# Another order of the side work in the attention phase of a two-layer transformer kernel

## Chip, cores and metric

One core of a Trainium2 chip runs the whole program. The metric is the time on the device in microseconds (us). Of the kernel before there are three timed runs: 962.37, 962.73 (the median) and 963.6 us.

## What is computed

The input is 2048 tokens of width 256 in float32. Two layers follow each other, each with attention, a residual and a LayerNorm, then a feed-forward part, a residual and a LayerNorm. The change lies in the attention of the second layer alone:

```python
q, k, v = (hidden @ w.T).reshape(B, 64, 32, 8) ...          # 32 heads of width 8
scores = einsum('bhqd,bhkd->bhqk', q, k) / sqrt(8) + rel_bias   # the kernel works on blocks of 256 tokens
attn   = softmax(scores, axis=-1)
ctx    = einsum('bhqk,bhkd->bhqd', attn, v)
x      = layernorm(x + ctx @ wo.T)
```

The shape that the kernel runs is 8 sequences of 256 tokens.

## The kernel before

The program is written out by hand for each engine (TensorE is PE, ScalarE is ACT, VectorE is DVE, GpSimd is POOL, SyncE is SP), with semaphores between them; each engine runs its list strictly in the written order. `phase2` is the attention of the second layer. It makes 8 passes, one for a sequence, and each pass has 32 slots, one for a head `h`. The passes overlap: while pass `i` works on its heads, the same slots carry what pass `i-1` still owes (its output) and what pass `i+1` needs ahead (its projections). This is called the side work below.

The work of every slot, called the head work:

- PE, in even slots, `scores(i, h)`: the score matmuls of heads h and h+1 (L956), into two of three PSUM banks. Which bank a head has comes from `SCORE_BANKS`, indexed by the head's number counted over all passes, modulo 3. It waits until the earlier users of both banks are read (`biased_ready`).
- DVE, `least(i, h)`: adds the bias to the scores and takes the row minimum (L2031, two halves), and writes the result into one of 7 buffers.
- ACT, `exponential(i, h)`: two exponentials (L1486).
- PE, `turn(i, h - 4)`: four transposes (L968) of the head four slots back. It waits for that head's exponential and for the `take` of the head two before it, whose bank it writes.
- ACT or DVE, `take`: copies the transposed head out of PSUM. ACT has 6 heads of 8 (L1496, in slot h+4), DVE 2 of 8 (L2041, in slot h+5).
- PE, `mix`, in slots 1, 5, 9, ...: the products of four heads with v (L985). Quad 0 of a pass is mixed in its slot 9, quads 6 and 7 of the pass before in slots 1 and 5. The first one waits for `vp_ready`, which ACT's `place_v` sets.

The side work, each item in the slot that the tables `PE2`, `ACT2` and `DVE2` (L78 to L82) give; on each engine it comes after the head work of that slot, so on PE after `turn` and `mix`, and ahead of the next slot's `scores`:

- `heads` n = 0 to 3: PE turns a quarter of q and k (L676), q first, after waiting that the copies of the quarter before are done; ACT copies q (`q_heads`, L1246), DVE copies k (`k_heads`, L1723). Quarters 0 and 1 of the next pass lie in slots 26 and 30 (27 and 31 on ACT and DVE), quarters 2 and 3 in slots 2 and 5 of the pass itself (3 and 5 on ACT and DVE).
- `x_turn` (PE, L641, slot 6), waiting for the last `q_heads` and `k_heads`; then `x_hi` (ACT, L1242) and `x_lo` (DVE, L1693).
- `v` (PE, 12 matmuls of 256 columns, slot 10), `qk` for two halves (PE, 6 matmuls of 512 columns each, slots 14 and 18), all by `product3` (L445 to L447); behind them `stage_v` (ACT, L1251), `hi_parts` (ACT, L1268, four instructions), `lo_parts` (DVE, L1716, four). They share one PSUM bank, as do `x_turn` and the k part of `heads`. `place_v` (ACT, L1260) puts v in place for `mix`.
- `outputs` (DVE, L2049), `c_turn` (PE, L691) and `context` (DVE, L1701, L1704), four times; `ct_turn` (PE, L699), `context_hi` (ACT, L1272), `context_lo` (DVE, L1708), `project` (PE, 12 matmuls, slot 22), then `add` (L1667), `statistics` (L1674, L1677) and `norm` (L1688) on DVE.

POOL and SP prepare weights for the last phase alongside, and store and load the rows of x.

Of the kernel before, what the change touches and what calls it, by code (L numbers as in the profile page):

```python
# [30 lines left out]
P = 128  # L31
T = 2048
E = 256
S = 256
# [7 lines left out]
H2, D2 = 32, 8  # L42
# [32 lines left out]

PE2 = dict(heads=(26, 30, 2, 5), x_turn=6, qk=(14, 18), c_turn=(8, 10, 12, 15), ct_turn=17, v=10,  # L78
           project=22)
ACT2 = dict(heads=(27, 31, 3, 5), place_v=5, x_hi=6, context_hi=19, hi_parts=(14, 18), stage_v=11)  # L80
DVE2 = dict(heads=(27, 31, 3, 5), outputs=(15, 23, 31, 6), x_lo=8, context=(9, 11, 13, 16),
            context_lo=21, add=24, statistics=27, norm=29, lo_parts=(16, 20))  # L82
TURN_LAG = 4

ACT_TAKES_EVEN = (0, 4)
SCORE_BANKS = (0, 1, 5)
# [6 lines left out]
def program(nc, x, rope, ln, aw0, wu1, aw2, rel, wu3, router, sel, out):  # L93
    with ExitStack() as ctx:
# [46 lines left out]
        ps = ctx.enter_context(nc.psum_tensor("ps", [P, NBANK, 512], F32))  # L141
# [12 lines left out]
        QT = cut(RT, 0, [8, S])  # L154
        KTT = cut(RT, 2048, [8, S])
# [171 lines left out]
        xt_ready = sems("xt_ready")  # L327
# [305 lines left out]
        def _(pe):  # L633
# [305 lines left out]
            def phase2():  # L939

                pe.wait_ge(ffn_step, 3 * iterations[1] - 2)
                pe.wait_ge(filled, 16 * FILLS)
                n = iterations[2]

                def scores(i, h, first):

                    if h % 8 == 0:
                        heads_out(2, i, h // 8 + 1)
                    if h >= 2 or not first:

                        pe.wait_ge(biased_ready, H2 * i + h - 1)
                    for t in range(2):
                        for n in (h, h + 1):
                            j, g = n % 4, n // 4
                            r = slice(32 * j, 32 * j + 32)
                            m = pe.matmul(ps[:, SCORE_BANKS[(H2 * i + n) % 3], S * t:S * (t + 1)], QT[r, g, P * t:P * (t + 1)], KTT[r, g, :],  # L956
                                          start=True, stop=True, tile_position=(32 * j, 0))
                            if t:
                                m.then_inc(score_ready[2], 1)

                def turn(i, h, first):

                    pe.wait_ge(prob_ready, H2 * i + h + 1)
                    if h >= 2 or not first:
                        taken(pe, i, h - 2)
                    for kt in range(2):
                        for t in range(2):
                            m = pe.transpose(ps[:, 2 + h % 2, S * kt + P * t:S * kt + P * (t + 1)],  # L968
                                             prob(H2 * i + h)[:, t, P * kt:P * (kt + 1)], ident[:])
                    m.then_inc(probT_turned, 1)  # L970

                def mix(i, quad, first):

                    if quad == 0:
                        pe.wait_ge(vp_ready[2], i + 1)
                    if quad % 2 == 0 and (quad or not first):

                        pe.wait_ge(o_copied[2], 4 * i + quad // 2)
                    taken(pe, i, 4 * quad + 2)
                    taken(pe, i, 4 * quad + 3)  # L980
                    for kt in range(2):
                        for j in range(4):
                            h = 4 * quad + j
                            at = (D2 + 1) * h
                            m = pe.matmul(ps[32 * j:32 * j + 32, MIX_BANK, S * (quad % 2):S * (quad % 2 + 1)],  # L985
                                          vp[:, kt, at:at + 32], probT(h)[:, kt, :], start=kt == 0, stop=kt == 1,
                                          skip_group_check=True, tile_position=(0, 32 * j))
                    m.then_inc(mixed2, 1)

                def one(i, first, left):  # L990

                    for h in range(H2):
                        if h % 2 == 0:
                            scores(i, h, first)
                        if h >= TURN_LAG or not first:
                            turn(i, h - TURN_LAG, first)
                        if h % 4 == 1 and (h >= 9 or not first):
                            mix(i if h >= 9 else i - 1, (h - 9) // 4 % 8, first)
                        if h in PE2["heads"][2:]:
                            heads(2, i, 2 + PE2["heads"][2:].index(h))  # L1000
                        if h == PE2["x_turn"]:
                            heads_out(2, i, 4)
                            if left:
                                x_turn(2, i + 1)
                        if h == PE2["qk"][0] and left:
                            pe.wait_ge(v_staged[2], i + 2)
                            qk(2, i + 1, 0)
                        if h in PE2["c_turn"] and not first:
                            c_turn(2, i - 1, PE2["c_turn"].index(h), 8)
                        if h == PE2["qk"][1] and left:  # L1010

                            pe.wait_ge(split_ready[2], 4 * (i + 1) + 2)
                            qk(2, i + 1, 1)
                        if h == PE2["ct_turn"] and not first:
                            ct_turn(2, i - 1)
                        if h == PE2["v"] and left:
                            pe.wait_ge(xt_ready[2], i + 2)
                            v(2, i + 1)
                        if h == PE2["project"] and not first:
                            project(2, i - 1)  # L1020
                        if h == PE2["heads"][0] and left:

                            pe.wait_ge(split_ready[2], 4 * (i + 1) + 4)
                            if not first:
                                pe.wait_ge(out_step[2], OUT_STEPS[2] * (i - 1) + 5)
                            heads(2, i + 1, 0)
                        if h == PE2["heads"][1] and left:
                            heads(2, i + 1, 1)

                passes(n, one)  # L1030

                pe.wait_ge(out_step[2], OUT_STEPS[2] * (n - 2) + 5)
                pe.wait_ge(xt_loaded[3], 16)
                for k in range(KT):
                    for t in range(4):
                        m = pe.transpose(ps[:, 6 + k, P * t:P * (t + 1)], xt_in_f[:, t, P * k:P * (k + 1)], ident[:])
                    m.then_inc(xt_turned[3], 1)
                for h in range(H2 - TURN_LAG, H2):
                    turn(n - 1, h, False)
                    if h == H2 - 3:  # L1040
                        mix(n - 1, H2 // 4 - 2, False)
                mix(n - 1, H2 // 4 - 1, False)
                for c in range(4):
                    c_turn(2, n - 1, c, 8, True)
# [606 lines left out]
        def _(dve):  # L1651
# [366 lines left out]
            def phase2():  # L2018
# [3 lines left out]
                def least(i, h, first):  # L2022

                    dve.wait_ge(score_ready[2], H2 * i + h + 1)
                    if h >= PROBS or not first:

                        dve.wait_ge(probT_turned, H2 * i + h - PROBS + 1)
                    apart(dve)
                    for t in range(2):
                        k = 2 * (h % 8) + t  # L2030
                        m = dve.tensor_tensor_reduce(prob(H2 * i + h)[:, t, :], ps[:, SCORE_BANKS[(H2 * i + h) % 3], S * t:S * (t + 1)],  # L2031
                                                     nbv[:, t, :], 1.0, -FMIN, ALU.add, ALU.min, mneg[:, k:k + 1])
                    m.then_inc(biased_ready, 1)

# [16 lines left out]
                def one(i, first, left):  # L2051
                    for h in range(H2):
# [19 lines left out]
                        if not first:  # L2072
                            if h in DVE2["context"]:
                                context(2, i - 1, DVE2["context"].index(h), D2)
                            if h == DVE2["context_lo"]:
                                context_lo(2, i - 1)
                            if h == DVE2["add"]:
                                dve.wait_ge(y_ready[2], i)
                                add(2, i - 1, 2, xr_a, (B_Y[2],))
                            if h == DVE2["statistics"]:  # L2080
                                statistics(2, i - 1, 2, xr_a)
                            if h == DVE2["norm"]:
                                norm(2, i - 1, 2, xr_a, xo_a)
# [513 lines left out]
```

## Time and profile before

| | us |
|---|---|
| median of the runs (3) | 962.73 |
| the profiled execution's own time | 962.37 |
| its span, first to last instruction | 960.3 |
| PE busy in the span | 878.3 (91%) |
| DVE busy | 705.5 (73%) |
| ACT busy | 690.4 (72%) |
| POOL busy | 261.8 (27%) |

```profile
## 2 busy tenths in 40 slices
PE   4768899999999999999999999999998999899995
DVE  6887878978875557889898989897987463365447
ACT  2778857768676337999999999999997133366646
PEclk9998999999999998999999999999999799999998
```

Each digit is the busy share of a fortieth of the span (24 us), in tenths. The attention of the second layer runs from slice 16 to slice 30 (366 to 735 us): there ACT and PE both show 9 in nearly every slice, and DVE 8 or 9. Behind it comes the mixture of experts. A busy PE is not PE at its peak, since the ends of pipelined matmuls are modelled.

### The profile page before, as it was taken

The numbers are of one execution on the slowest core, as the hardware profiler recorded it, in microseconds if no ns is written. First come the engines' busy times: TensorE is split into PE (matmuls) and PEld (weight loads), VectorE is DVE, ScalarE is ACT, GpSimd is POOL, SyncE is SP. The second block draws the span as 40 slices with busy tenths as digits, with TensorE's granted clock in tenths as the row PEclk, the third lists the DMA queues.
The fourth block names the chain that finished last, engine by engine and source line by source line (L and its number), as shares of the span: only waits on it lengthen the run. The fifth ranks groups of instructions, "written<-read, shape, count | busy, mean of one in ns | idle before, by whom it ended". The sixth has DMA issues, their size and how long they took to land.

```text
span 960.3 us, 21104 instructions
## 1 busy us (share of the span) xinstructions
PE 878.3 (91%) x7200; PEld 716.1 (75%) x7200; DVE 705.5 (73%) x2130; ACT 690.4 (72%) x1538; POOL 261.8 (27%) x360
## 2 busy tenths in 40 slices
PE   4768899999999999999999999999998999899995
PEld 2547788788878897677767677767666988788884
DVE  6887878978875557889898989897987463365447
ACT  2778857768676337999999999999997133366646
POOL 0345632323343121101111112020202356344422
PEclk9998999999999998999999999999999799999998
DMA  6203022010010101010202020201013112244434
GB/s 199 67 1 102 10 78 73 29 33 13 13 44 13 40 27 50 21 28 1 69 2 69 9 61 9 60 10 49 18 57 117 38 50 86 81 112 121 113 137 176
DMA packets 54761, 54.87 MB, mean 57 GB/s; under 512 B 17953, under 2 KB 48929, under 8 KB 54658
## 3 DMA queue, kind: packets, MB, share of 16 engines
q1 hardware_dynamic: 51250, 44.18, 15.6%
q0 software_dynamic: 3408, 9.34, 2.9%
q8 instruction: 61, 1.00, 0.4%
q14 instruction: 42, 0.34, 0.1%
HBM read 32.85 MB, written 20.65 MB: 56 GB/s over the span
## 4 chain that ended last, share of the span: by engine, by line
PE 49%; DVE 18%; ACT 18%; issue 8%; POOL 4%; DMA 3%; DVEq 0%; SPq 0%; ACTq 0%; POOLq 0%
PE ps L445 10%; PE ps L446 8%; PE ps L447 8%; PE ps L968 5%; ACT G L1486 4%; ACT G L1496 3%; ACT wu_rows L1486 3%; POOL xs L2494 3%; PE ps L985 3%; PE ps L956 3%; PE ps L676 2%; PE ps L691 2%; DVE G L2031 2%; PE ps L749 2%; ACT RT L1246 1%
## 5 line engine op out<-in xcount | busy, mean ns | idle before, releaser
L1486 ACT ACTIVATE G<-G,small 128x256 f32<-128x256 f32 x296 | 133.4, 515 | 7.0 <-DVE small L2031 7.0
L445 PE MATMUL ps<-WU 128*128 128x256 f32 x384 | 116.9, 304 | 17.3 <-DVE wu_rows L1853 6.7
L2031 DVE CUSTOM_DVE_ANT_0 G<-ps,nb 128x256 f32<-128x256 f32 x296 | 111.5, 420 | 20.6 <-PE ps L956 17.8
L1496 ACT COPY G<-ps 128x512 f32<-128x512 f32 x192 | 113.2, 590 | 9.5 <-PE ps L968 9.5
L2393 POOL TENSOR_SCALAR_AFFINE_SELECT G<-G 128x256 f32<-128x256 f32 x128 | 76.2, 619 | 146.2 <-ACT G L1331 146.1
L446 PE MATMUL ps<-WU 128*128 128x256 f32 x384 | 108.4, 282 | 0.0
L447 PE MATMUL ps<-WU 128*128 128x256 f32 x384 | 108.3, 282 | 0.0
L1486 ACT ACTIVATE wu_rows<-wu_rows,small 128x256 f32<-128x256 f32 x216 | 98.0, 516 | 3.4 <-DVE small L2031 3.4
L968 PE MATMUL ps<-ident,G 128*128 128x128 f32 x592 | 92.6, 283 | 4.6 <-ACT G L1496 3.3
L2031 DVE CUSTOM_DVE_ANT_0 wu_rows<-ps,nb 128x256 f32<-128x256 f32 x216 | 81.7, 419 | 14.6 <-PE ps L956 13.4
L445 PEld LDWEIGHTS ps<-WU 128*128 128x128 f32 x384 | 72.7, 189 | 25.7 <-DVE WU L1859 9.2
L2360 POOL TENSOR_SCALAR small<-small 128x2 f32<-128x2 f32 x16 | 7.1, 442 | 287.7 <-DVE small L1677 287.7
L968 PEld LDWEIGHTS ps<-ident,G 128*128 128x128 f32 x592 | 65.1, 142 | 20.3 <-issue 8.9
L1331 ACT ACTIVATE G<-ps 128x768 f32<-128x768 f32 x64 | 52.3, 817 | 36.9 <-PE ps L732 33.0
L676 PE MATMUL ps<-ident,RT 128*128 128x128 f32 x512 | 71.8, 285 | 3.4 <-DVE G L1704 1.6
L446 PEld LDWEIGHTS ps<-WU 128*128 128x128 f32 x384 | 73.1, 190 | 0.4
L447 PEld LDWEIGHTS ps<-WU 128*128 128x128 f32 x384 | 73.0, 190 | 0.0
L968 PE MATMUL ps<-ident,wu_rows 128*128 128x128 f32 x432 | 67.6, 281 | 4.3 <-ACT G L1496 3.9
L985 PE MATMUL ps<-G 128*32 128x256 f32 x1024 | 68.6, 385 | 0.8 <-ACT G L1496 0.8
L676 PEld LDWEIGHTS ps<-ident,RT 128*128 128x128 f32 x512 | 59.7, 146 | 11.6 <-issue 5.0
L956 PE MATMUL ps<-RT 32*128 32x256 f32 x512 | 64.7, 330 | 3.6 <-DVE small L2031 2.8
L956 PEld LDWEIGHTS ps<-RT 32*128 32x128 f32 x512 | 38.3, 185 | 38.1 <-issue 21.7
(251 smaller groups left out, 2368.9 us busy)
## 6 DMA issues: line engine op xcount, KB each, us to landing
xs<-G SPq DMA_DIRECT2D x8, 645.0 KB, 6.7
G<-xs SPq DMA_DIRECT2D x39, 128.0 KB
G<-x SPq DMA_DIRECT2D x17, 256.0 KB, 3.5
G<-in_x SPq DMA_DIRECT2D x16, 256.0 KB, 2.9
wu_rows<-yy SPq DMA_DIRECT2D x8, 512.0 KB, 7.1
x<-G SPq DMA_DIRECT2D x15, 256.0 KB, 3.1
wu_rows<-in_wu SPq DMA_DIRECT2D x8, 384.0 KB, 5.4
wraw<-in_wu SPq DMA_DIRECT2D x8, 256.0 KB, 2.8
```

Of the source, the lines that this page charges most:

```text
L445: pe.matmul(o, lh, rh, start=start, stop=False, skip_group_check=True)
L446: pe.matmul(o, lh, rl, start=False, stop=False, skip_group_check=True)
L447: return pe.matmul(o, ll, rh, start=False, stop=stop, skip_group_check=True)
L676: m = pe.transpose(ps[:, bank, S * g + P * t:S * g + P * (t + 1)], w[:, t, 2 * n + g, :], ident[:])
L956: m = pe.matmul(ps[:, SCORE_BANKS[(H2 * i + n) % 3], S * t:S * (t + 1)], QT[r, g, P * t:P * (t + 1)], KTT[r, g, :], start=True, stop=True, ...
L968: m = pe.transpose(ps[:, 2 + h % 2, S * kt + P * t:S * kt + P * (t + 1)], prob(H2 * i + h)[:, t, P * kt:P * (kt + 1)], ident[:])
L985: m = pe.matmul(ps[32 * j:32 * j + 32, MIX_BANK, S * (quad % 2):S * (quad % 2 + 1)], vp[:, kt, at:at + 32], probT(h)[:, kt, :], start=kt = ...
L1331: act.square(U(p), ps[:, b:b + 2, 0:384]).then_inc(squared, 1)
L1486: m = act.activation(p, p, ACT.Exp, scale=-1.0, bias=mneg[:, k:k + 1])
L1496: act.copy(probT(h), halves(2 + h % 2)).then_inc(probT_act, 1)
L2031: m = dve.tensor_tensor_reduce(prob(H2 * i + h)[:, t, :], ps[:, SCORE_BANKS[(H2 * i + h) % 3], S * t:S * (t + 1)], nbv[:, t, :], 1.0, -FMI ...
L2393: m = pool.affine_select(out=u, in_=u, compare_op=ALU.is_ge, fill=0.0, base=0, pattern=[[0, 2], [1, P]], channel_multiplier=-1)
```

## The change

Items of side work move to other slots, `statistics` loses its own slot and follows `add`, and two waits of PE trade places so that each stands where its item now is. The bank of a head is taken from its number within the pass, and so the first `scores` of a pass waits until head 31 of the pass before is read, where it waited for head 30.

```diff
-PE2 = dict(heads=(26, 30, 2, 5), x_turn=6, qk=(14, 18), c_turn=(8, 10, 12, 15), ct_turn=17, v=10,
+PE2 = dict(heads=(26, 30, 2, 4), x_turn=6, qk=(9, 15), c_turn=(8, 10, 12, 14), ct_turn=17, v=21,
            project=22)
-ACT2 = dict(heads=(27, 31, 3, 5), place_v=5, x_hi=6, context_hi=19, hi_parts=(14, 18), stage_v=11)
-DVE2 = dict(heads=(27, 31, 3, 5), outputs=(15, 23, 31, 6), x_lo=8, context=(9, 11, 13, 16),
-            context_lo=21, add=24, statistics=27, norm=29, lo_parts=(16, 20))
+ACT2 = dict(heads=(27, 31, 3, 5), place_v=7, x_hi=6, context_hi=18, hi_parts=(10, 16), stage_v=22)
+DVE2 = dict(heads=(27, 31, 3, 5), outputs=(15, 23, 31, 6), x_lo=8, context=(9, 11, 13, 15),
+            context_lo=20, add=24, norm=28, lo_parts=(12, 19))
...
-                        pe.wait_ge(biased_ready, H2 * i + h - 1)
+                        pe.wait_ge(biased_ready, H2 * i + max(h - 1, 0))
...
-                            m = pe.matmul(ps[:, SCORE_BANKS[(H2 * i + n) % 3], S * t:S * (t + 1)], ...
+                            m = pe.matmul(ps[:, SCORE_BANKS[n % 3], S * t:S * (t + 1)], ...
...
                         if h == PE2["qk"][0] and left:
-                            pe.wait_ge(v_staged[2], i + 2)
+                            pe.wait_ge(xt_ready[2], i + 2)
                             qk(2, i + 1, 0)
...
                         if h == PE2["v"] and left:
-                            pe.wait_ge(xt_ready[2], i + 2)
+
+                            pe.wait_ge(split_ready[2], 4 * (i + 1) + 4)
                             v(2, i + 1)
...
                         if h == PE2["heads"][0] and left:
 
-                            pe.wait_ge(split_ready[2], 4 * (i + 1) + 4)
+                            pe.wait_ge(v_staged[2], i + 2)
...
-                        m = dve.tensor_tensor_reduce(prob(H2 * i + h)[:, t, :], ps[:, SCORE_BANKS[(H2 * i + h) % 3], ...
+                        m = dve.tensor_tensor_reduce(prob(H2 * i + h)[:, t, :], ps[:, SCORE_BANKS[h % 3], ...
...
                                 add(2, i - 1, 2, xr_a, (B_Y[2],))
-                            if h == DVE2["statistics"]:
                                 statistics(2, i - 1, 2, xr_a)
```

## Rows read from the trace of the kernel before

**Rows 1.** Windows: one pass, then two stretches where the clock fell; columns as its second line.
```profile
core 0: us, PE busy (x) PEld busy (x) DVE busy (x) ACT busy (x) POOL busy (x), PEclk, DMA share, GB/s
605.35:651.66 46.31, 44.70 (x412) 32.81 (x413) 40.45 (x170) 44.05 (x105) 7.12 (x9) 1.00 0.13 36
...
366.00:368.00 2.00, 0.56 (x6) 0.36 (x6) 1.26 (x6) 0.08 (x1) 0.00 (x0) 0.99 0.00 0
368.00:370.00 2.00, 2.00 (x11) 1.77 (x12) 1.85 (x11) 1.62 (x4) 0.22 (x1) 0.50 0.00 0
```

**Rows 2.** Timeline of PE, slots 0 to 14: start, us, engine, line, operation [idle before <-releaser].
```profile
548.17 0.50 PE L956 MATMUL ps<-RT 32*128 32x256 f32 x4
...
554.62 0.63 PE L968 MATMUL ps<-ident,G 128*128 128x128 f32 x4 [0.16 <-ACT G L1496]
555.17 1.07 PE L985 MATMUL ps<-G 128*32 128x256 f32 x16
556.18 1.09 PE L676 MATMUL ps<-ident,RT 128*128 128x128 f32 x8
557.20 0.50 PE L956 MATMUL ps<-RT 32*128 32x256 f32 x4
...
558.85 0.66 PE L641 MATMUL ps<-ident,G 128*128 128x128 f32 x4 [0.56 <-ACT RT L1246]
...
561.79 1.07 PE L985 MATMUL ps<-G 128*32 128x256 f32 x16
562.79 0.50 PE L956 MATMUL ps<-RT 32*128 32x256 f32 x4
...
569.00 0.50 PE L956 MATMUL ps<-RT 32*128 32x256 f32 x4
...
569.85 0.47 PE L445 MATMUL ps<-AW,RT 128*128 128x512 f32 x1
...
571.31 0.60 PE L968 MATMUL ps<-ident,wu_rows 128*128 128x128 f32 x4
```

**Rows 3.** Timeline of ACT, slots 3 to 7 of the same pass.
```profile
555.19 0.57 ACT L1246 CAST RT<-ps 128x512 fp32r<-128x512 f32 x1
...
556.94 0.58 ACT L1496 COPY G<-ps 128x512 f32<-128x512 f32 x1
...
558.21 0.58 ACT L1246 CAST RT<-ps 128x512 fp32r<-128x512 f32 x1
558.68 0.64 ACT L1260 COPY G<-G 128x512 f32<-128x512 f32 x1
559.20 0.92 ACT L1486 ACTIVATE G<-G,small 128x256 f32<-128x256 f32 x2
560.01 0.59 ACT L1242 CAST RT<-ps 128x512 fp32r<-128x512 f32 x1
```

**Rows 4.** Timeline of DVE, same pass: heads 31 and 0, and two waits.
```profile
548.33 0.41 DVE L2031 CUSTOM_DVE_ANT_0 G<-ps,nb 128x256 f32<-128x256 f32 x1
...
550.22 0.41 DVE L2031 CUSTOM_DVE_ANT_0 G<-ps,nb 128x256 f32<-128x256 f32 x1
...
557.31 0.69 DVE L1723 CAST RT<-ps 128x512 fp32r<-128x512 f32 x1 [1.51 <-PE ps L676]
...
563.50 0.42 DVE L2031 CUSTOM_DVE_ANT_0 wu_rows<-ps,nb 128x256 f32<-128x256 f32 x1 [0.35 <-PE ps L956]
```

**Rows 5.** Timeline of ACT, slots 14 to 28 of the same pass.
```profile
571.72 1.18 ACT L1268 ACTIVATE RT<-ps 128x256 fp32r<-128x256 f32 x4
572.77 0.60 ACT L1496 COPY G<-ps 128x512 f32<-128x512 f32 x1
...
579.25 0.62 ACT L1496 COPY G<-ps 128x512 f32<-128x512 f32 x1
...
585.33 0.91 ACT L1486 ACTIVATE wu_rows<-wu_rows,small 128x256 f32<-128x256 f32 x2
...
592.33 0.91 ACT L1486 ACTIVATE G<-G,small 128x256 f32<-128x256 f32 x2 [0.35 <-DVE small L2031]
```

**Rows 6.** Timeline of PE, slots 21 to 24 of the same pass.
```profile
580.01 0.63 PE L968 MATMUL ps<-ident,wu_rows 128*128 128x128 f32 x4 [0.41 <-ACT G L1496]
...
581.57 0.50 PE L956 MATMUL ps<-RT 32*128 32x256 f32 x4
...
584.74 0.50 PE L956 MATMUL ps<-RT 32*128 32x256 f32 x4
```

**Rows 7.** Timeline of DVE, slots 27 and 28 of the same pass.
```profile
589.89 0.75 DVE L1674 BATCH_NORM_STATS2 small<-G 128x6 f32<-128x256 f32 x2
...
591.52 0.41 DVE L2031 CUSTOM_DVE_ANT_0 G<-ps,nb 128x256 f32<-128x256 f32 x1
```

More of the change, by code:

```diff
@@ L955, in scores @@
                             r = slice(32 * j, 32 * j + 32)
-                            m = pe.matmul(ps[:, SCORE_BANKS[(H2 * i + n) % 3], S * t:S * (t + 1)], QT[r, g, P * t:P * (t + 1)], KTT[r, g, :],
+                            m = pe.matmul(ps[:, SCORE_BANKS[n % 3], S * t:S * (t + 1)], QT[r, g, P * t:P * (t + 1)], KTT[r, g, :],
                                           start=True, stop=True, tile_position=(32 * j, 0))
@@ L2030, in least @@
                         k = 2 * (h % 8) + t
-                        m = dve.tensor_tensor_reduce(prob(H2 * i + h)[:, t, :], ps[:, SCORE_BANKS[(H2 * i + h) % 3], S * t:S * (t + 1)],
+                        m = dve.tensor_tensor_reduce(prob(H2 * i + h)[:, t, :], ps[:, SCORE_BANKS[h % 3], S * t:S * (t + 1)],
                                                      nbv[:, t, :], 1.0, -FMIN, ALU.add, ALU.min, mneg[:, k:k + 1])
```

## The prediction, made before the changed kernel was run

> **What bounds the kernel now.** I read the page's slices first: between 366 and 735 us PE and ACT both stand at 9. The change touches nothing outside. Then I read the windows cut at one `x_turn` and the next, which give one pass: 46.31 us, PE busy 44.70, ACT 44.05, DVE 40.45 [rows 1]. So PE has 1.61 us of gaps a pass and ACT 2.26. Two engines are full to 95 and 97%, and a new wait on either is close to a loss in full, unless it falls where the other engine leads. That is what the timelines show. From slot 30 to slot 6 ACT runs without a gap and PE waits for it: 0.16 us before turn(1), 0.56 before `x_turn` [rows 2]. From `x_turn` to slot 16 PE runs without a gap and ACT and DVE wait for it. Slots 16 to 23 change hands (PE waits 0.41 us at turn(17), [rows 6]); slots 24 to 28 hang on DVE, whose head 28 lets ACT go on 0.35 us late [rows 5].
>
> **The delays that I use**, each a difference of two starts. ACT's `q_heads` to PE's next use: 558.21 to 558.85, 0.64 [rows 2, 3]. `scores` to the first half of `least`: 562.79 to 563.50, 0.71 [rows 2, 4]; `least` to exponential: 591.52 to 592.33, 0.81 [rows 5, 7]; so scores to exponential 1.52. ACT's `take` to the turn that reuses its bank: 579.25 to 580.01, 0.76 [rows 5, 6]. Pitches on ACT: exponential pair 0.81 (559.20 to 560.01), `place_v` 0.52, a copy 0.47 [rows 3], `hi_parts` 1.05 (571.72 to 572.77, [rows 5]). On PE: turn then mix 0.55, mix 1.01, heads 1.02 [rows 2], `qk` 1.46 (569.85 to 571.31, [rows 2]); v has as many columns and I take 1.5 for it. A turn to its `take` I take at 0.64 like the copy's other hop, an estimate. For `place_v` to mix I take its 0.64 us plus the 0.06 that lies between a copy's end (558.79) and its user, 0.70.
>
> **Part 1, heads 3 from slot 5 to slot 4 on PE.** It may start only when ACT has copied quarter 2, and that stays in ACT's slot 3, at 555.19 [rows 3]: so at 555.83. In slot 5 that was nearly hidden (556.18 behind the mix, [rows 2]). In slot 4 it stands ahead of turn(1), which ran at 554.62. PE is some 1.5 us ahead of ACT there, stands still until 555.83, and turn(1) comes at 556.83 instead. Queued behind it: take(1) on ACT, 557.47 instead of 556.94 [rows 3], so ACT is 0.53 late. Then mix and scores(6): 556.83 + 0.55 + 1.01 = 558.39 instead of 557.20; exponential 6 at 559.91 instead of 559.20, although `place_v` (0.52) is no longer ahead of it. ACT is thus 0.71 + 0.52 = 1.2 us behind. What it gains is DVE's 1.51 us wait for the k quarter [rows 4], which nobody waits for. `x_turn` waits for `q_heads` 3, now at 558.74, and starts at 559.38, 0.53 late.
>
> **Part 2, place_v from ACT slot 5 to slot 7.** ACT now does exponential 6 (559.91), `x_hi` (560.72), take(3) (561.19), exponential 7 (561.66), `place_v` (562.47). Mix quad 0 in slot 9 needs it: 563.17, where it ran at 561.79 [rows 2]. PE is 1.4 us late. Before, this copy was ready at 559.3, and the mix never waited.
>
> **Part 3, qk half 0 in slot 9, v gone from slot 10.** The same amount of PE work, but slot 9 lies ahead of scores(10), and slot 10's v lay behind it. scores(10) comes at 563.17 + 1.01 + 1.46 = 565.64 instead of 562.79 [rows 2], exponential 10 at 567.16. ACT has done heads 8 and 9 (two takes, two pairs: 562.99 + 2.56) at 565.55 and stands for 1.6 us; before it stood 1 us in slot 11 for v. Then `hi_parts`, now in slot 10, puts 1.05 us ahead of take(7): 569.02, and turn(9), mix and scores(14) follow at 569.78, 570.33 and 571.34 instead of 569.00 [rows 2]. PE is 2.3 us late with one dense block done in both orders.
>
> **Part 4, the rest of the row.** qk half 1 (slot 15) again stands ahead of scores(16). ACT waits about 0.6 us for turn(12), then has `hi_parts` 1 ahead of take(13) and `context_hi` ahead of take(15). Followed on with the same pitches, take(15) comes at about 580.6 instead of 579.25 [rows 5] and turn(17) at 581.4 instead of 580.01 [rows 6]: PE's lag has shrunk to 1.4, since v is still to come. It comes at once: mix, v, scores(22) at 581.4 + 0.55 + 1.01 + 1.5 = 584.5 instead of 581.57 (+2.9), and ACT, which has run out of heads, stands for 1.3 us more. project follows in the very next slot. Exponential 23 comes at about 588.1 instead of 585.33 [rows 5], scores(24) at about 587.5 instead of 584.74 [rows 6]: +2.8 us, with all side work equal.
>
> **Part 5, DVE and the banks.** `statistics` (0.75 us of it in [rows 7]) goes from slot 27 to slot 24, inside the same DVE-bound stretch: head 28 is not later for it, but head 25 is, by 1 us. ACT then catches up with its own work; I put 0.2 on this, between 0 and 0.6. The last wait: scores(0) ran at 548.17, and would now start some 0.8 us after head 31's `least` (548.33), at 549.15. Head 0's `least` ran only at 550.22 [rows 4], and needs scores by 549.5. So the bank change costs nothing alone; its 1 us is hidden by PE's 0.16 + 0.16 + 0.56 of waits that follow. With part 1 that cover is partly gone; 0 to 0.5 a pass, taken at 0. `norm` in slot 28, the other `context` and `c_turn` slots: zero, each stands beside an engine that waits anyway, at most 0.3 the one or the other way.
>
> **The sum.** A full pass costs 2.8 + 0.2 = 3.0 us, six passes 18. The first pass owes no earlier output, so ACT has fewer gaps to lose, and I count the same waits of parts 1 to 4 there at 3.5 (2 to 4). The last pass has no next pass to feed: only parts 1 and 2 bear, 1.0 (0.3 to 1.5). Together 22.5 us on the profiled execution's 962.37 (span 960.3 and 2.1 around it), 984.9; the median of the runs lies 0.4 above the profiled one. Chains followed overstate a little, as any slack that I missed lowers them: I say 984. With each pass between 1.9 and 3.8 us and the ends at their bounds the forecast's own range is 976 to 991.
>
> **Rivals.** *Even spacing pays.* The dense blocks stood in slots 10, 14, 18, 22 on PE and their copies in a bunch on ACT; place_v no longer delays exponential 6. If PE's gaps of 1.61 us a pass [rows 1] closed, seven passes would give 11 us: 951. For it: the 0.56 and 0.41 us waits are behind ACT's copies. Against: `q_heads` 3 lies ahead of `place_v` on ACT, so the 0.56 isn't touched, and three new waits are longer than both. 10%. The Trainium skill ("Perfetto Trace Analysis", Optimization Strategy) says that where the most-contended engine changes over time, interleaving the regimes may help; by that rule the change should gain, and the rows of slots 4, 9 and 22 speak against it.
>
> *Only the first waits count.* PE loses 1.4 us up to mix 0, and from there on the freed 1.5 us of v let it catch up, since ACT buffers the late scores. Then a pass costs 1.2 to 1.5: 7 x 1.4 = 10, 972. 15%.
>
> *The clock falls.* At 366 us, PE busy for 0.56 of 2 us, the granted clock went from 1.00 to 0.50 (2.4 to 1.2 GHz) in the next 2 us [rows 1]. The wait in slot 4 is 1.3 us, and if it did the same each pass, some 6 us at half clock would add about 3 us of PE time, 7 x 3 = 21: 1005. Against: PE was fuller before and after. 7%. The Trainium skill ("TensorE: Matmul & The Clock Gate", Part 1) says that an idle array is put to 1.2 GHz; the trace agrees at 366 us, and whether this wait is enough no row shows.
>
> *No change*, because the waits only replace others: 5%. The forecast has 63%.
>
> **Chances and range.** 0.2% (2 us) is what a measurement can tell from nothing. Slower 0.85, same 0.05, faster 0.10. The range 966 to 996 holds the forecast, nearly all of the 972 case and neither 951 nor 1005.
>
> **What would show it.** A pass between two `x_turn` of about 49.3 us. PE idle before L676 in slot 4 for over 1 us, released by L1246. PE idle before L985 in slot 9, released by L1260, about 0.8 us. ACT idle before exponential 10 (1.6 us) and 22 (1.3 us), released by DVE L2031, with DVE waiting for L956. A granted clock of 1.00 throughout. If the pass is under 46.3, or PE doesn't wait in slot 4, parts 1 to 3 are wrong.

## The result

The changed kernel takes 986.62 us (median of four runs, 986.07 to 989.0), the kernel before 963.16 us (four runs). The ratio is 1.0245, with a 95% interval from 1.0229 to 1.026. The forecast was 984 us in a range of 966 to 996.

From the page of the changed kernel (span 984.2 us), busy share in tenths for each fortieth of the span:

```profile
## 2 busy tenths in 40 slices
PE   4768899999999998899999999999988999999994
...
DVE  6877878888865557778787878787877563365437
ACT  2778767867675338989898888888898323366646
```

The phase now runs from 368 to 761 us (366 to 734 before), and neither ACT nor PE is at 9 throughout. One pass in windows, from one `x_turn` to the next, beside the row of before [rows 1]:

```profile
525.07:574.67 49.60, 45.21 (x413) 32.77 (x412) 40.49 (x170) 44.07 (x104) 6.82 (x8) 1.00 0.12 34
```

The work is the same: ACT's busy time is 44.07 us after 44.05, DVE's 40.49 after 40.45. Only the pass is longer, by 3.3 us, and so is each of the six intervals between these starts (by 3.1 to 3.3 us).

The longest waits of PE in a pass of the changed kernel (start, us, operation, idle before and releaser), the counterpart of [rows 2] and [rows 6]:

```profile
571.19 1.09 PE L676 MATMUL ps<-ident,RT 128*128 128x128 f32 x8 [1.05 <-ACT RT L1247]
...
574.67 0.66 PE L641 MATMUL ps<-ident,G 128*128 128x128 f32 x4
...
578.53 1.07 PE L985 MATMUL ps<-G 128*32 128x256 f32 x16 [0.54 <-ACT G L1261]
...
596.87 0.63 PE L968 MATMUL ps<-ident,wu_rows 128*128 128x128 f32 x4 [0.88 <-ACT G L1497]
...
602.95 0.50 PE L956 MATMUL ps<-RT 32*128 32x256 f32 x4
```

`heads` waits for the copy of the quarter before (L1247 is L1246 of before), mix quad 0 for `place_v` (L1261), turn(17) for take(15). The 0.56 us before `x_turn` is gone; it was paid earlier, in slot 4. Six more waits of PE in this pass are of 0.16 to 0.53 us. ACT's waits in the same pass, beside [rows 3] and [rows 5]:

```profile
570.54 0.59 ACT L1247 CAST RT<-ps 128x512 fp32r<-128x512 f32 x1
...
572.75 0.59 ACT L1497 COPY G<-ps 128x512 f32<-128x512 f32 x1 [0.33 <-PE ps L968]
...
575.18 0.91 ACT L1487 ACTIVATE G<-G,small 128x256 f32<-128x256 f32 x2 [0.56 <-DVE small L2032]
...
577.88 0.60 ACT L1261 COPY G<-G 128x512 f32<-128x512 f32 x1
...
582.63 0.91 ACT L1487 ACTIVATE wu_rows<-wu_rows,small 128x256 f32<-128x256 f32 x2 [1.58 <-DVE small L2032]
...
591.21 0.59 ACT L1497 COPY G<-ps 128x512 f32<-128x512 f32 x1 [0.67 <-PE ps L968]
...
596.10 0.63 ACT L1497 COPY G<-ps 128x512 f32<-128x512 f32 x1
...
601.59 0.91 ACT L1487 ACTIVATE G<-G,small 128x256 f32<-128x256 f32 x2 [1.44 <-DVE small L2032]
603.54 0.91 ACT L1487 ACTIVATE wu_rows<-wu_rows,small 128x256 f32<-128x256 f32 x2
...
607.03 0.91 ACT L1487 ACTIVATE wu_rows<-wu_rows,small 128x256 f32<-128x256 f32 x2 [0.83 <-DVE small L2032]
```

In the order of their start: take(1), exponentials 6 and 10, take(12), exponentials 22 and 25 come late. The sum of the waits is 5.4 us, where ACT had 2.3 us of gaps.

### The profile page after: what moved, and what is told of

The parts are those of the page before. It is cut to its first block, busy times and chain, and to the rows that moved or that the text cites. A ratio compares the mean times of both kernels' runs of the same rounds, so it can differ in the third digit from the quotient of the medians.

```text
span 984.2 us, 21097 instructions
## 1 busy us (share of the span) xinstructions
PE 878.8 (89%) x7200; PEld 713.4 (72%) x7200; DVE 704.7 (72%) x2130; ACT 690.3 (70%) x1538; POOL 260.7 (26%) x360
## 4 chain that ended last, share of the span: by engine, by line
PE 46%; ACT 22%; DVE 15%; issue 8%; POOL 4%; DMA 3%; DVEq 0%; SPq 0%; ACTq 0%; POOLq 0%
PE ps L445 10%; PE ps L447 9%; PE ps L446 8%; ACT G L1487 6%; ACT G L1497 4%; ACT wu_rows L1487 4%; PE ps L985 4%; PE ps L968 3%; PE ps L676 3%; POOL xs L2494 3%; PE ps L956 2%; ACT RT L1269 2%; PE ps L749 2%; ACT RT L1247 1%; PE ps L1154 1%
```

## The experiments

Twelve kernels were run. The whole-program times of the small ones scatter by more than their effect, so beside the ratio each has its pass, read as the interval between two `x_turn` in its trace; before has 46.31 to 46.34 us in four of its six intervals, 46.50 in one and 44.05 in the first, whose pass owes no earlier output. "Phase" is the time from the first `scores` to the last mix, 367.4 us before (366.43 to 733.79) and 393.5 us changed (367.97 to 761.43).

A part of some phases belongs to the clock. Right behind the start of the phase the granted clock stands at 0.50 (1.2 GHz) for about 7 us, before and in the changed kernel alike. In heads4 and after_order_even it stands there for about 10 us, in banks and take_dve for about 3, in v21_only for about 14 us in all and in after_even for about 17. One short stretch at 0.50 lengthens a pass by 1.2 us in v21_only (48.80 after 47.59) and by 1.5 in after_even. By these two prices, an estimate, the clock accounts for 1 to 5 us of the phases of those kernels that have more of it, and takes some 1.5 us off the two that have less. The passes in the table are all at 1.00.

| kernel | ratio to before, interval | pass, us | against 46.34 | phase, us |
|---|---|---|---|---|
| changed | 1.0245 (1.0229 to 1.026) | 49.60 | +3.26 | 393.5 |
| heads4 | 1.0086 (1.006 to 1.0113) | 47.08 | +0.74 | 375.5 |
| placev7 | 1.003 (1.0016 to 1.0044) | 46.62 | +0.28 | 370.3 |
| banks | 1.0006 (0.9987 to 1.0025) | 46.58 | +0.24 | 368.6 |
| stats24 | 1.0001 (0.9986 to 1.0016) | 46.56 | +0.22 | 369.0 |
| dense_odd | 1.0119 (1.0087 to 1.0151) | 47.95 | +1.61 | 380.0 |
| order_even | 1.0016 (1.0001 to 1.0031) | 46.25 | -0.09 | 367.6 |
| qk9_only | 1.002 (1.0009 to 1.003) | 46.56 | +0.22 | 370.4 |
| v21_only | 1.0132 (1.0115 to 1.0149) | 47.59 | +1.25 | 379.6 |
| after_order_even | 1.0142 (1.0125 to 1.0159) | 47.83 | +1.49 | 382.0 |
| after_even | 1.039 (1.0365 to 1.0415) | 50.28 | +3.94 | 401.6 |
| take_dve | 1.0032 (1.0016 to 1.0048) | 47.21 | +0.87 | 372.3 |
| x7 | 0.9982 (0.9969 to 0.9995) | 45.90 | -0.44 | 365.1 |

**heads4.**

```diff
-PE2 = dict(heads=(26, 30, 2, 5), ...
+PE2 = dict(heads=(26, 30, 2, 4), ...
```

> The kernel before, with only the fourth heads item of PE moved from slot 5 to slot 4. Theory (each early item waits for a copy and blocks what PE has queued behind it): PE stands for over 1 us before L676 in slot 4, turn(1) and scores(6) come late, exponential 6 is 0.5 to 0.7 us late, and each of the 8 passes grows by that: +4 to +5 us, 967 to 968. Rival (this falls into slack, since PE waits 0.56 us before x_turn anyway): within 1 us of before.

Measured: 968.12 us against 960.55 on its chip. The timeline of PE in its trace:

```profile
608.18 1.09 PE L676 MATMUL ps<-ident,RT 128*128 128x128 f32 x8 [1.35 <-ACT RT L1246]
```

and the one of ACT behind it:

```profile
609.75 0.59 ACT L1496 COPY G<-ps 128x512 f32<-128x512 f32 x1 [0.33 <-PE ps L968]
```

The wait is the 1.3 us of part 1, and it is not slack: the pass grows by 0.74 us. The rival falls. The expected +4 to +5 us was too little: the runs show 7.6 and the phase 8.2. Counted from the first `scores` of a pass to that of the next, the six full passes grow by 0.71 to 0.76 us, the last by 1.06, but the first by 2.65 (42.83 to 45.48 us). There the clock had a part. It stood at 0.50 up to about 375 us in the kernel before and up to about 381 in heads4 (windows of before, then of heads4):

```profile
374.00:382.00 8.00, 7.45 (x67) 5.60 (x66) 5.98 (x25) 7.77 (x19) 0.85 (x2) 0.95 0.47 141
372.00:382.00 10.00, 9.11 (x45) 7.25 (x48) 6.20 (x26) 7.74 (x18) 0.00 (x0) 0.53 0.31 96
```

**placev7.**

```diff
-ACT2 = dict(heads=(27, 31, 3, 5), place_v=5, ...
+ACT2 = dict(heads=(27, 31, 3, 5), place_v=7, ...
```

> The kernel before, with only place_v on ACT moved from slot 5 to slot 7. Theory: alone it frees exponential 6 by 0.5 us, but the mix of quad 0 waits for place_v until about 562.13 where it ran at 561.79: +0.3 us a pass, +2 to +3 us in all, 965 to 966. Rival (taking place_v off the way of exponential 6 helps): 0.3 us a pass less, 960 to 961.

Measured: 963.18 us against 960.55, the pass +0.28 us, as expected; the rival falls. PE's timeline has the one new wait:

```profile
566.02 1.07 PE L985 MATMUL ps<-G 128*32 128x256 f32 x16 [0.25 <-ACT G L1260]
```

**banks.**

```diff
-  pe.wait_ge(biased_ready, H2 * i + h - 1)
+  pe.wait_ge(biased_ready, H2 * i + max(h - 1, 0))
-  SCORE_BANKS[(H2 * i + n) % 3]   # and (H2 * i + h) % 3 on DVE
+  SCORE_BANKS[n % 3]              # and h % 3
```

> The kernel before, with only the bank indexed by the head within its pass and the wait for head 31 at the start of a pass. Theory: PE waits about 0.5 to 1 us before the first scores of a pass, and the waits of PE that follow (0.16, 0.16, 0.56 us) give it back: 0 to +0.3 us at each of 7 boundaries, 963 to 965. Rival (a wait on PE is lost in full): +0.9 us each, 969.

Measured: 961.03 us against 960.55, no difference that the runs can tell; the pass +0.24 us. PE's timeline:

```profile
548.90 0.50 PE L956 MATMUL ps<-RT 32*128 32x256 f32 x4 [1.00 <-DVE small L2031]
...
558.76 0.66 PE L641 MATMUL ps<-ident,G 128*128 128x128 f32 x4 [0.51 <-ACT RT L1246]
```

One microsecond of new wait costs a quarter of it. The two 0.16 us waits before turn(29) and turn(1) are gone, and the one before `x_turn` is 0.05 shorter. By starts, the stretch around turn(29) is 0.41 us shorter than before (`scores` to `scores`, 2.46 after 2.87 us) and the one around turn(1) 0.35 (`scores` to mix, 3.78 after 4.13).

**stats24.**

```diff
-  ... add=24, statistics=27, norm=29, ...
+  ... add=24, statistics=24, norm=28, ...
```

> The kernel before, with only statistics in slot 24 and norm in slot 28. Theory: exponential 25 is 0.8 to 1 us late, and ACT gets back only its 0.35 us wait at exponential 28: +0.2 to +0.6 us in each of 7 passes, 964 to 967. Rival (all of it is made up, as DVE has the same work in the stretch): within 0.5 us of before.

Measured: 960.03 us against 960.55, and the pass +0.22 us: by the runs alone the rival could stand; in the trace five of the six intervals lie at 46.56 to 46.59 us, where the same five of before are 46.31 to 46.50. ACT's timeline shows the late exponential 25:

```profile
589.64 0.91 ACT L1486 ACTIVATE wu_rows<-wu_rows,small 128x256 f32<-128x256 f32 x2 [0.84 <-DVE small L2031]
```

The 0.35 us wait at exponential 28 is gone in exchange, as expected.

**dense_odd.**

```diff
-  qk=(14, 18), c_turn=(8, 10, 12, 15), v=10        hi_parts=(14, 18), stage_v=11, context_hi=19
+  qk=(9, 15),  c_turn=(8, 10, 12, 14), v=21        hi_parts=(10, 16), stage_v=22, context_hi=18
-  context=(9, 11, 13, 16), context_lo=21, lo_parts=(16, 20)
+  context=(9, 11, 13, 15), context_lo=20, lo_parts=(12, 19)
# and the waits of qk, v and heads as in the change
```

> The kernel before, with only the move of the projections and what hangs on them: qk in slots 9 and 15, v in 21, their copies, and context_hi, context_lo and the last c_turn and context one slot earlier; heads, place_v, statistics, norm and banks as before. Theory (a dense block in an odd slot stands ahead of the next scores and starves DVE and ACT): exponentials 10 and 22 wait 1.3 to 1.6 us each, a pass grows by 1.3 to 2.2 us, 7 passes +9 to +15: 972 to 978. Rival (most of the change's cost comes from the waits in slots 4 and 9): under +5 us.

Measured: 970.76 us against 959.98, the pass +1.61 us. This is half of the change's cost. ACT's timeline:

```profile
525.03 0.91 ACT L1486 ACTIVATE G<-G,small 128x256 f32<-128x256 f32 x2 [1.46 <-DVE small L2031]
...
533.61 0.58 ACT L1496 COPY G<-ps 128x512 f32<-128x512 f32 x1 [0.67 <-PE ps L968]
...
543.98 0.91 ACT L1486 ACTIVATE wu_rows<-wu_rows,small 128x256 f32<-128x256 f32 x2 [1.43 <-DVE small L2031]
```

**order_even.** The same order qk, qk, v, but behind `scores`:

```diff
-  qk=(14, 18), v=10        hi_parts=(14, 18), stage_v=11        lo_parts=(16, 20)
+  qk=(10, 14), v=18        hi_parts=(11, 15), stage_v=19        lo_parts=(12, 16)
```

> The kernel before, with the order qk, qk, v as in the changed kernel but all three in even slots, behind scores (qk in 10 and 14, v in 18; copies one slot behind). Theory (the odd slot costs, not the order): within 4 us of before, 960 to 967. Rival (v last costs, whatever the slot): +9 us or more, like the odd version.

Measured: 962.57 us against 959.98, and a pass of 46.25 us, 0.09 shorter. So the order costs a pass nothing and the place costs it 1.70 us. Place means both: which side of `scores` a block is on, and how far along the pass it stands.

**qk9_only and v21_only** take the place apart, from order_even on:

```diff
-  qk=(10, 14), hi_parts=(11, 15)      # qk9_only
+  qk=(9, 14),  hi_parts=(10, 15)
-  v=18, stage_v=19                    # v21_only
+  v=21, stage_v=22
```

> order_even with the first half of qk alone moved from slot 10 to slot 9 (hi_parts 0 from 11 to 10). Theory: exponential 10 waits 1.4 us and take(7) stands behind hi_parts, a pass grows from 46.25 to between 46.8 and 47.2 us. Rival (slot 21 carries the cost): under 46.5.

> order_even with v alone moved from slot 18 to slot 21, next to project in 22 (stage_v from 19 to 22). Theory: it stands ahead of scores(22), exponential 22 waits some 1.4 us, and a pass grows from 46.25 to between 46.8 and 47.3 us. Rival (slot 9 carries the cost): under 46.5.

Measured: qk9_only 962.63 us against 960.37 and 46.56 us a pass, +0.31 on order_even; v21_only 972.61 and 47.59, +1.34. Both miss their expectation, one below and one above; together they are 1.65 of the 1.70 us that lie between order_even and dense_odd. ACT in qk9_only and then in v21_only:

```profile
523.89 0.91 ACT L1486 ACTIVATE G<-G,small 128x256 f32<-128x256 f32 x2 [1.45 <-DVE small L2031]
...
531.01 0.59 ACT L1496 COPY G<-ps 128x512 f32<-128x512 f32 x1 [0.49 <-PE ps L968]
```

```profile
546.67 0.91 ACT L1486 ACTIVATE wu_rows<-wu_rows,small 128x256 f32<-128x256 f32 x2 [1.01 <-DVE small L2031]
```

Exponential 10 waits the 1.45 us that I expected, but costs only 0.31: in exchange, three waits of ACT that order_even has in slots 7 to 15 (0.92, 0.41 and 0.27 us) go, and 1.45 + 0.49 is only 0.34 more than their 1.60. The wait at exponential 22 is shorter and the cost is more than its length, 1.34 us. The timeline of PE shows where the rest is lost: ahead of v, in slots 19 to 21. With v gone from slot 18, PE runs up against ACT and DVE there and stands four times, for 0.41, 0.35, 0.19 and 0.29 us, 1.24 in all; order_even has no wait in these slots and one of 0.19 us in slot 22. The first two:

```profile
539.38 0.63 PE L968 MATMUL ps<-ident,wu_rows 128*128 128x128 f32 x4 [0.41 <-ACT G L1496]
540.36 0.50 PE L956 MATMUL ps<-RT 32*128 32x256 f32 x4 [0.35 <-DVE small L2031]
```

Then v comes, with project one slot behind it, and ACT and DVE starve in turn. So the waits ahead of v make up most of the cost, and how much of the 1.34 us the odd slot has by itself no run shows, since none moves v to slot 20 alone. The whole-program time holds something else besides. In the fifth interval of v21_only, 48.80 us long, the clock fell behind a stretch in which PE was busy for 5.18 of 6 us:

```profile
582.50:588.50 6.00, 5.18 (x48) 3.33 (x48) 5.69 (x25) 5.58 (x16) 0.00 (x0) 1.00 0.00 0
588.50:594.50 6.00, 5.86 (x41) 3.86 (x42) 2.75 (x13) 4.76 (x12) 0.00 (x0) 0.72 0.01 3
```

**after_order_even.** The changed kernel with order_even's places:

> The changed kernel with the projections in even slots as in order_even (qk 10 and 14, v 18, copies and the context items where order_even has them), all else as changed (heads in slot 4, place_v in 7, banks, statistics in 24). Periods of a pass in the traces: before 46.34 us, changed 49.60, the odd placement alone +1.61, order_even alone -0.09. Theory (the parts add): 49.60 - 1.70 = 47.9 us a pass, phase total -12 to -13, 973 to 975. Rival (the parts feed on each other, as the 50.27 us of after_even hint): 49 us or more a pass, 982 or more.

Measured: 974.03 us against 960.37, a pass of 47.83. The parts add: 46.25 + 0.74 + 0.28 + 0.24 + 0.22 is 47.73. The rival, that they feed on each other, falls for this kernel.

**after_even.** The changed kernel with its blocks one slot aside:

```diff
-  qk=(9, 15),  v=21        hi_parts=(10, 16), stage_v=22
+  qk=(10, 16), v=20        hi_parts=(11, 17), stage_v=21
```

> The changed kernel with its three dense blocks moved to the next or last even slot (qk in 10 and 16, v in 20, hi_parts 11 and 17, stage_v 21). Theory: the starved exponentials go, a pass loses about 1.5 to 2 us of its 3.27, 7 passes -10 to -14: 972 to 976. Rival (waits in slots 4 and 9 carry the cost): 983 or more.

Measured: 998.45 us, 12 slower than the changed kernel, where I had expected 10 to 14 faster; a pass of 50.28, 0.68 longer. The long waits at exponentials 10 and 22 are gone, but PE has two new ones. Its timeline:

```profile
642.29 0.66 PE L691 MATMUL ps<-ident,G 128*128 128x128 f32 x4 [1.30 <-DVE G L1705]
...
651.92 0.39 PE L445 MATMUL ps<-AW,RT 128*128 128x256 f32 x1 [1.29 <-DVE RT L1717]
```

`c_turn` 3 waits for a `context` that stands on DVE behind `lo_parts` 0, and that one waits for ACT's `hi_parts` 0; v in slot 20 waits for `lo_parts` 1 of slot 19. In after_order_even `lo_parts` 0 waits on DVE for the same 1.13 us, and neither wait of PE is there: `c_turn` 3 stands in slot 15, two behind its `context` and not one, and v two behind `lo_parts` 1. Where a block stands to `scores` is thus only half of the rule: a user on PE needs room behind the copy that it waits for. And two of its passes took 51.77 us, since the clock fell. Windows of one of them:

```profile
538.00:544.00 6.00, 4.70 (x34) 3.66 (x34) 5.93 (x27) 4.92 (x13) 0.00 (x0) 1.00 0.00 0
544.00:550.00 6.00, 4.49 (x43) 2.84 (x41) 4.21 (x18) 6.00 (x16) 0.00 (x0) 0.98 0.00 0
550.00:556.00 6.00, 6.00 (x46) 5.11 (x47) 2.65 (x14) 3.20 (x8) 0.00 (x0) 0.74 0.00 0
```

PE was busy 4.70 and 4.49 of 6 us, and then the granted clock was 0.74 on average over 6 us, part of it at 1.2 GHz; the pass cost 1.5 us more. The longest gap of PE in these 12 us of the first two windows is 1.3 us.

**take_dve.**

```diff
-ACT_TAKES_EVEN = (0, 4)
+ACT_TAKES_EVEN = (4,)
```

> The kernel before, with one more copy in 8 on DVE instead of ACT (heads 0, 8, 16, 24; ACT keeps 5 of 8). ACT's 44.05 us of a pass fall by 1.9, DVE's 40.45 rise by 2.4 to 43. If ACT is the bound where PE waits for it (slots 30 to 6), a pass gains up to 1 us: 955 to 960. If DVE's chain in slots 24 to 31 decides, a pass gets 0.5 us longer or more: 966 or more. I hold the second a little likelier.

Measured: 963.19 us against 959.98, a pass of 47.21 us. ACT's busy time fell to 42.70 us and DVE's rose to 42.75; ACT then waits 0.83 us at exponential 28, released by DVE. The second expectation holds for the pass (0.5 us or more).

**x7**, the version that the waits point to: order_even with

```diff
-  x_turn=6, x_hi=6, x_lo=8
+  x_turn=7, x_hi=7, x_lo=9
```

> order_even with x_turn and x_hi in slot 7 and x_lo in slot 9. PE waits 0.56 us before x_turn in slot 6; in slot 7 turn(3) comes first and the wait should go. Theory (PE bounds the stretch behind x_turn): up to -0.5 us a pass, 45.75 to 46.1 us, 957 to 961. Rival (the wait goes to the next user of ACT's copies): 46.25 or more.

Measured: 959.33 us against 960.37; the ratio 0.9982 has an interval of 0.9969 to 0.9995, so it is faster than the kernel before by a little, by the pass 0.44 us. Its pass in windows:

```profile
512.72:558.62 45.90, 44.74 (x412) 32.81 (x412) 40.58 (x170) 43.95 (x105) 6.51 (x9) 1.00 0.13 36
```

The 0.56 us wait before `x_turn` is gone, and 0.35 us of it is gained. Of 45.90 us PE is busy for 44.74, so 1.2 us of gaps are left in this order.

## Why the prediction was right, and where it was off

The steps of the pass can be compared one by one, as times behind ACT's copy of quarter 2 (555.19 in [rows 3], 570.54 changed):

| event | before | foretold | measured |
|---|---|---|---|
| heads 3 may start | 0.99 | 0.64 | 0.65 |
| take(1) | 1.75 | 2.28 | 2.21 |
| x_turn | 3.66 | 4.19 | 4.13 |
| exponential 6 | 4.01 | 4.72 | 4.64 |
| mix quad 0 | 6.60 | 7.98 | 7.99 |
| exponential 10 | about 9.1 | 11.97 | 12.09 |
| turn(17) | 24.82 | about 26.2 | 26.33 |
| exponential 23 | 30.14 | about 32.9 | 33.00 |
| scores(24) | 29.55 | about 32.3 | 32.41 |

Parts 1 to 4 came out to 0.13 us or better: 2.86 us at scores(24) where 2.8 was foretold. Part 5 was undersized: 0.2 us for `statistics` and 0 for the banks, where the rest of the pass lost 0.40. Alone they cost 0.22 and 0.24 us. The bank term of 0 was wrong as a number; its bound of 0.5 held, and so did the reason in the main, since three quarters of its wait are hidden by shorter waits behind it. Two waits that were named as signs came out smaller, in slot 4 (1.05 us for 1.3) and in slot 9 (0.54 for 0.8); PE had waited elsewhere by then, 0.53 us before scores(0) and 0.29 before turn(4).

My reading of which part is dear was off. Part 3 looked the dearest at scores(14), 2.3 us late. Tried alone, slot 9 costs 0.31 and v in slot 21 costs 1.34, so part 4 carried it.

The terms of the sum missed by more, all in one direction. Counted from the first `scores` of a pass to that of the next, and for the last pass to its last mix:

| | foretold | measured |
|---|---|---|
| first pass | 3.5 (2 to 4) | 4.64 (42.83 to 47.47 us) |
| six full passes | 18 | 19.54 |
| last pass | 1.0 (0.3 to 1.5) | 1.92 (46.47 to 48.39 us) |
| phase | 22.5 | 26.1 |

The two ends lie outside their bounds. In the first pass the moves of the projections cost more than in the others: in dense_odd it grows by 2.67 us, a full one by 1.61. On the last pass I put parts 1 and 2 alone. They cost more there than in a full pass, 1.06 us in heads4 (0.74) and 0.62 in placev7 (0.28), and the other moves, which I had at nothing there, cost 0.37 us in stats24 and 0.47 in dense_odd. For placev7 the trace shows the wait at mix quad 0, 0.54 us where the other passes have 0.25:

```profile
706.04 1.07 PE L985 MATMUL ps<-G 128*32 128x256 f32 x16 [0.54 <-ACT G L1260]
```

I had also lowered the sum by 0.9 us, as chains followed should overstate; this one fell short by 3.6. That the median still came to within 2.6 us of 984 is in part luck. What follows the phase took 226.5 us in the profiled execution of before and 222.8 in the changed one, and what comes ahead of it 366.4 and 368.0. I summed onto one execution and took both as fixed. Over the fourteen profiled executions the stretch behind the phase lies between 220.6 and 227.9 us, and it goes with the granted clock there (windows of banks, changed and before):

```profile
734.51:955.10 220.59, 201.21 (x1316) 179.84 (x1316) 115.48 (x282) 105.72 (x258) 88.74 (x112) 0.97 0.35 110
761.43:984.20 222.77, 204.07 (x1316) 182.85 (x1316) 114.51 (x282) 105.26 (x258) 88.04 (x112) 0.96 0.35 108
733.79:960.30 226.51, 208.81 (x1316) 186.87 (x1316) 115.63 (x282) 105.83 (x258) 89.26 (x112) 0.94 0.35 107
```

The work is the same, and at 0.94 PE is busy for it 4.7 us longer than at 0.96 and 7.6 longer than at 0.97. The six executions with 225 us or more have 0.93 to 0.95 there, the eight with less 0.95 to 0.97. No run shows what decides it.

Of the rivals, even spacing was wrong: PE's 0.56 and 0.41 us became 1.05 and 0.88. "Only the first waits count" was wrong too: placing the dense blocks cost 1.61 us a pass alone. The clock rival did not come true in the changed kernel, whose full passes all show 1.00 and whose first has the same 7 us at 0.50 as before; its wait of 1.05 us in slot 4 was not enough. The clock did fall in after_even and v21_only. The Trainium skill ("TensorE: Matmul & The Clock Gate", Part 1) puts an idle array at 1.2 GHz; in after_even the clock fell although PE was at work for 4.49 of the 6 us before. The Trainium skill ("Perfetto Trace Analysis", Optimization Strategy) says that interleaving regimes may help; for the changed kernel the trace says the opposite, 3.26 us more a pass, while x7, which also places the same work otherwise, gains 0.44.

## What to carry to other kernels

When two engines are full, a new wait is cheap only where its engine would soon have waited anyway, and only up to that lead: 1.00 us cost 0.24 in banks, 1.35 us cost 0.74 in heads4. Read the lead, slot by slot, as the difference between the two timelines. A long block ahead of the `scores` that feed DVE and ACT cost 0.31 us (qk in slot 9). Taking a long block out of a slot can cost as much as putting it into another, since its engine then runs up against the others there (v in slot 21). Give the user of a copy a slot of room behind it (`c_turn` 3 and v in after_even). Price each moved item by its own run: the longest new wait (1.45 us) cost 0.31, and a shorter one (1.01 us) came with 1.34. And compare the granted clock of the parts that the edit doesn't touch, before a difference of a few us in the whole time is put down to the edit.

## What I had not expected of the hardware

In after_even the clock fell in a stretch where PE was still busy for about 75% of the time (4.49 of 6 us, no gap longer than 1.3 us), in two passes of the six. A third pass has the same busy times, 4.70 and 4.49 us in windows at the same place (590 to 602 us), and stayed at 1.00. In v21_only it fell in the fifth interval behind 5.18 busy us of 6.
